# Gram-Schmidt row by two fp32r matmuls, and casts moved from VectorE to ScalarE, in the expert stage of a four-layer kernel

### What is the reference?

```python
def _L0_cond_ref(input_tensor, expert_idx, Wi, bi, Wo, bo, gamma, beta):
    ...
    h = jax.nn.gelu(jnp.einsum('bsh,bhi->bsi', input_tensor, Wi_b) + bi_b[:, None, :], approximate=False)
    o = jnp.einsum('bsi,bih->bsh', h, Wo_b) + bo_b[:, None, :]
    r = o + input_tensor
    mu = jnp.mean(r, axis=-1, keepdims=True)
    var = jnp.mean(jnp.square(r - mu), axis=-1, keepdims=True)
    y = (r - mu) * jax.lax.rsqrt(var + LN_EPS)
    return y * g_b[:, None, :] + be_b[:, None, :]

def gram_schmidt(X):
    for i in range(r):
        q = Q[:, i]
        q = q / (jnp.linalg.norm(q) + EPS)
        Q = Q.at[:, i].set(q)
        coeffs = q @ Q[:, i + 1:]
        Q = Q.at[:, i + 1:].add(-jnp.outer(q, coeffs))
    return Q
```

### What does the change do?

The Gram-Schmidt vectors get a high part (ScalarE) and a low part (VectorE) in each tile, and the row is picked by two fp32r matmuls after block 5 instead of one fp32 matmul after block 3. ScalarE casts the hidden blocks 4 to 7 to their high parts, after the last Gelu of the tile and before the normalised output, and both halves of the first matrix of the next expert. A Gelu on one column is issued ahead of the stage.

```diff
-        sel = sb("sel", [2 * R, 2, R])
+        sel = sb("sel", [2 * R, 2, R], F32R)
+        uvt_h = sb("uvt_h", [2 * R, D], F32R)
+        uvt_l = sb("uvt_l", [2 * R, D], F32R)
...
-                        if f == 3:
+                        if f == 5:
                             pe.wait_ge(s["gs_sel"], apart(pe, g + 1))
-                            pe.matmul(ps[0:2 * R, 6, 0:D], sel[:, :, :], uvt[:, :], start=True, stop=True)\
+                            pe.wait_ge(s["gs_low"], apart(pe, g + 1))
+                            pe.matmul(ps[0:2 * R, 6, 0:D], sel[:, :, :], uvt_h[:, :], start=True, stop=False)
+                            pe.matmul(ps[0:2 * R, 6, 0:D], sel[:, :, :], uvt_l[:, :], start=False, stop=True)\
                                 .then_inc(s["gs_row"], 1)
...
+            act.activation(warm[:, 0:1], k("freq"), ACT.Gelu)
             a_xhi(0)
             with act.Fori(0, E) as e:
                 g0, g1 = bounds(act, 0, e)
                 act.wait_ge(s["a_w_in"], e * 32 + 32)
-                act.wait_ge(s["a_fc2"], g0)
-                for n in (2, 3):
+                for n in range(4):
+                    if n == 2:
+                        act.wait_ge(s["a_fc2"], g0)
                     hi, _, staged = w_piece(n)
-                    act.activation(hi, staged, ACT.Copy).then_inc(s["a_w_mid"], 1)
+                    act.activation(hi, staged, ACT.Copy).then_inc(s["a_w_hi" if n < 2 else "a_w_mid"], 1)
                 with act.Fori(g0, g1) as g:
+                    act.wait_ge(s["gs_step"], g + 1)
+                    act.activation(uvt_h[:, :], uvt, ACT.Copy).then_inc(s["gs_high"], 1)
                     for f in range(FC):
...
-                        if f == 3:
+                        if f == 5:
                             act.wait_ge(s["gs_row"], g + 1)
                             act.activation(ps[0:2 * R, 7, 0:D], ps[0:2 * R, 6, 0:D], ACT.Square,
                                            accum_out=gs[:, 0:1]).then_inc(s["gs_norm2"], 1)
+                    for j in (2, 3):
+                        act.wait_ge(s["a_gelu"], g * (FC // 2) + j + 1)
+                        act.activation(hid_h[:, 2 * j:2 * j + 2, :], hid[:, 2 * j:2 * j + 2, :], ACT.Copy)\
+                            .then_inc(s["a_hi2"], 1)
                     normalise_out("a", g, g * 16)
                     a_xhi(g + 1)
...
             def a_weight(e, n):
                 hi, lo, staged = w_piece(n)
-                dve.tensor_copy(hi, staged).then_inc(s["a_w_hi"], 1)
                 dve.wait_ge(s["a_w_hi"], 2 * e + n + 1)
                 low(lo, staged, hi).then_inc(s["a_w_lo"], 1)
 
             def a_tile(g):
-                dve.wait_ge(s["gs_step"], g)
+                dve.wait_ge(s["gs_step"], g + 1)
                 gs_select(g)
                 finish("a", g, xb[:, :, :], 1e-12)
+                dve.wait_ge(s["gs_high"], g + 1)
+                low(uvt_l[:, :], uvt, uvt_h[:, :]).then_inc(s["gs_low"], 1)
                 for j in range(FC // 2):
-                    dve.wait_ge(s["a_gelu"], g * (FC // 2) + j + 1)
-                    split_hidden(j, s["a_hi"], g * (FC // 2) + j + 1, s["a_split"])
+                    if j < 2:
+                        dve.wait_ge(s["a_gelu"], g * (FC // 2) + j + 1)
+                        split_hidden(j, s["a_hi"], 2 * g + j + 1, s["a_split"])
+                    else:
+                        dve.wait_ge(s["a_hi2"], 2 * g + j - 1)
+                        f = slice(2 * j, 2 * j + 2)
+                        low(hid_l[:, f, :], hid[:, f, :], hid_h[:, f, :]).then_inc(s["a_split"], 1)
                     if j == 2:
                         gs_dot(g)
                 gs_step(g)
                 a_xlo(g + 1)
```

More of the change, by code:

```diff
@@ L146, in build @@
         out_rows = sb("out_rows", [P, CLS - 1, D], F32R)
-        warm = sb("warm", [P, 1])
+        warm = sb("warm", [P, 2])
         bk_head = sb("bk_head", [P, KC, 2])
@@ L320, in build @@
             wrap_ready emb_done emb_out
-            gs_sel gs_row gs_norm2 gs_dot gs_norm gs_step gs_done
+            gs_sel gs_high gs_low gs_row gs_norm2 gs_dot gs_norm gs_step gs_done
             m_ps m_sb m_hi_ready m_ready vblk_zero
-            a_w_in a_w_hi a_w_lo a_x_in a_xT a_xh a_xl a_xb a_fc1 a_gelu a_hi a_split a_fc2 a_res a_stat a_var
+            a_w_in a_w_hi a_w_lo a_x_in a_xT a_xh a_xl a_xb a_fc1 a_gelu a_hi a_hi2 a_split a_fc2 a_res a_stat a_var
             a_rstd a_shift a_norm a_gain a_y a_out blank_xb blank_ps raw_in raw_hi raw_lo c_filled b_w_in b_w_hi b_w_lo a_w_last a_w_mid
@@ L1203, in c_scale @@
                 last.then_inc(s["c_scaled"], 1)
-            act.activation(warm[:, :], k("freq"), ACT.Gelu)
+            act.activation(warm[:, 1:2], k("freq"), ACT.Gelu)
             act.sem_inc(s["c_gelu"], 1)
@@ L1345, in _ @@
             dve.tensor_copy(uvt[:, :], ps[0:2 * R, 4, 0:D]).then_inc(s["turned"], 1)
+            dve.wait_ge(s["turned"], 4)
+            dve.sem_inc(s["gs_step"], 1)
             dve.wait_ge(s["setup_act"], 3)
@@ L1446, in _ @@
             with dve.Fori(0, E) as e:
-                dve.wait_ge(s["a_w_in"], e * 32 + 32)
                 a_weight(e, 0)
@@ L1456, in _ @@
             dve.wait_ge(s["emb_out"], 16)
-            dve.wait_ge(s["gs_step"], n_a)
+            dve.wait_ge(s["gs_step"], n_a + 1)
             then(dve.tensor_tensor_reduce(junk[:, :], uvt[:, :], uvt[:, :], 1.0, 0.0, ALU.mult, ALU.add, gs[:, 0:1]))
```

### What did one profiled run look like?

One profiled execution on the slowest core, in us unless ns is written; L12 is line 12 of the kernel. 1 busy time (PEld: TensorE's weight loads), 2 busy tenths in 40 slices (PEclk: granted clock), 3 DMA queues, 4 the chain that ended last, 5 costly groups with the idle time before them and its releaser, 6 DMA issues.

```text
span 1748.9 us, 47889 instructions
## 1 busy us (share of the span) xinstructions
PE 1565.2 (89%) x15349; PEld 1483.3 (85%) x15350; DVE 1309.5 (75%) x2748; ACT 960.8 (55%) x1780; POOL 899.7 (51%) x794
## 2 busy tenths in 40 slices
PE   2899999999993699999999999999999999677896
PEld 1889988988892599999999999999999998567795
DVE  5888888888884577878787777778787875388865
ACT  1555455455542456565666666665656665255564
POOL 0554655555553656565656556565656562044433
PEclk9999999999996799999999999999999999799998
DMA  7321221222115424243433434343424330133321
GB/s 212 129 91 51 91 91 43 95 91 92 40 46 125 87 51 87 58 90 60 87 66 80 72 72 76 67 83 61 90 58 89 65 64 13 43 97 97 88 66 42
DMA packets 234887, 135.90 MB, mean 78 GB/s; under 512 B 155727, under 2 KB 223081, under 8 KB 234345
## 3 DMA queue, kind: packets, MB, share of 16 engines
q1 hardware_dynamic: 234857, 135.53, 33.8%
HBM read 106.64 MB, written 28.84 MB: 77 GB/s over the span
## 4 chain that ended last, share of the span: by engine, by line
PE 67%; DVE 14%; issue 9%; ACT 2%; POOL 2%; DMA 2%; SPq 1%; DVEq 1%; ACTq 0%; POOLq 0%
PE ps L354 19%; PE ps L356 16%; PE ps L355 16%; PE ps L774 5%; PE ps L645 4%; DVE ht_h L1572 3%; PE ps L748 2%; PE ps L762 2%; DVE hid_h L1360 2%; DVE ht_l L1355 1%; DVE hid_l L1355 1%; DVE stats L1368 1%; PE ps L828 1%; PE ps L688 1%; POOL rstd L1897 1%
## 5 line engine op out<-in xcount | busy, mean ns | idle before, releaser
L1355 DVE TENSOR_TENSOR hid_l<-hid,hid_h 128x512 fp32r<-128x512 f32 x319 | 251.9, 791 | 130.4 <-ACT hid_h L1089 90.5
L354 PE MATMUL ps<-xh,wc_hi 128*128 128x256 f32 x720 | 217.3, 302 | 42.3 <-DVE xl L1355 25.1
L354 PE MATMUL ps<-wc_hi,hid_h 128*128 128x256 f32 (+1 forms) x680 | 198.7, 292 | 13.7 <-DVE hid_l L1355 13.7
L356 PE MATMUL ps<-xh,wc_lo 128*128 128x256 f32 x720 | 208.4, 290 | 0.0
L355 PE MATMUL ps<-xl,wc_hi 128*128 128x256 f32 x720 | 208.2, 289 | 0.0
L354 PEld LDWEIGHTS ps<-xh,wc_hi 128*128 128x128 f32 x720 | 141.9, 197 | 66.3 <-DVE xl L1355 25.8
L1744 POOL TENSOR_TENSOR rstd<-vare,minus_half 128x2 f32<-128x2 f32 x99 | 72.3, 730 | 241.8 <-DVE vare L1377 241.8
L355 PE MATMUL ps<-wc_lo,hid_h 128*128 128x256 f32 (+1 forms) x680 | 192.4, 283 | 0.0
L356 PE MATMUL ps<-wc_hi,hid_l 128*128 128x256 f32 (+1 forms) x680 | 192.3, 283 | 0.0
L1847 POOL TENSOR_TENSOR stage<-stage,amax 128x1024 f32<-128x1024 f32 x64 | 122.1, 1908 | 115.8 <-DVE amax L1534 115.8
L1825 POOL TENSOR_TENSOR stage<-stage,maskf 128x1024 f32<-128x1024 f32 x64 | 164.8, 2596 | 3.4 <-DMA stage<-fside_Bx16xSxS 3.4
(11 more groups left out here) (274 smaller groups left out, 5110.9 us busy)
## 6 DMA issues: line engine op xcount, KB each, us to landing
stage<-fside_Bx16xSxS SPq DMA_DIRECT2D x128, 256.0 KB, 5.1
ada<-emb_dram SPq DMA_DIRECT2D x128, 128.0 KB, 2.9
xin<-x SPq DMA_DIRECT2D x144, 64.0 KB, 2.1
l_out<-yout SPq DMA_DIRECT2D x35, 256.0 KB, 2.3
shared<-l_out SPq DMA_DIRECT2D x35, 256.0 KB, 2.7
out<-stage SPq DMA_DIRECT2D x140, 64.0 KB, 2.0
stage<-L_cond_Wi SPq DMA_DIRECT2D x8, 1024.0 KB, 5.1
stage<-L_cond_Wo SPq DMA_DIRECT2D x8, 1024.0 KB, 7.6
```

What stands on the lines that cost most here:

```text
L354: pe.matmul(o, lhs[0], rhs[0], start=first, stop=False)
L356: return pe.matmul(o, lhs[1], rhs[0], start=False, stop=last)
L1355: return dve.tensor_tensor(out_t, whole, high.bitcast(F32), ALU.subtract)
```

### What were the times without the change?

| what | value |
| --- | --- |
| profiled execution: its own time, span | 1750.68 us, 1748.9 us |
| granted TensorE clock over the span | 0.963 |
| 50 to 530 us (expert stage): busy PE, DVE, ACT, POOL | 450.64, 404.75, 245.16, 265.49 of 480 us |
| ScalarE table loads in 40 to 525 us, at L1017 and at L1012 | 34 and 8, 1283 ns each |
| VectorE's cast of two hidden blocks (L1360), median | 426 ns, 136 of them |
| chain that ended last: PE, DVE | 67%, 14% of the span |

### Did it help?

New time over old: 1.012, so slower.

The changed kernel takes 1770.71 us (median of four runs, 1766.24 to 1773.09) against 1751.22 us before: a ratio of 1.012, 95% interval 1.0095 to 1.0145. It is slower, by 19.5 us.

What follows compares the result with a forecast made beforehand. Two near-equal limits: TensorE's work and the VectorE chain to the low input. Casts 1.05 us less 0.3 give 0.75; with 0.1 slack, +0.65 on some 26 tiles, +17 us; changes of expert nil: 1768 us, range 1733 to 1782.

Steps and rivals of the forecast that it cites:

- The push by the casts: Steady tile: two ScalarE casts between last Gelu and yout delay yout, GpSimd and VectorE's low input by about 1.05 us.
- The saving at the row: TensorE in each tile: two fp32r matmuls replace two fp32 passes of 0.64 us, about 0.3 us less.
- A slack of 0.1 us: Steady tile, between VectorE finishing the low input and TensorE's next first matmul: 0.1 us taken off the delay.
- the VectorE chain: Steady tile: VectorE operations ending in the next low input, lengthened by GpSimd; a limit nearly equal to TensorE's own work.
- +0.65: Each of some 26 steady tiles: 0.75 us net delay with 0.1 us of slack, +17 us in all.
- Changes of expert: Where the stage moves to the next expert: shorter and longer TensorE waits offset each other, about nil.
- a shorter wait of TensorE for the low first matrix: At a change of expert: ScalarE's early weight casts shorten TensorE's 1.7 us wait; no separate size given.
- the row's wait for a low part that comes late on VectorE: At a change of expert: row matmul waits for a low part after the statistics, VectorE held by GpSimd; no size.
- ScalarE's 42 table loads: ScalarE: the warm Gelu removes most of these 1.28 us loads, which stand in a wait with slack.
- The way to the other side: Steady tile: small operation runs ahead of GpSimd, TensorE bounds tiles at 12.6 us, about 1737 us; chance of faster 0.35.

### Why was the prediction right?

**The cause.** The forecast was slower, 1768 us, and the kernel took 1770.7 us, for the reason given. The main cause is ScalarE's two casts of hidden blocks, placed between the last Gelu and the normalised output. They start that output 1.04 us later in each tile, counted from Gelu's last pair. GpSimd's gain and offset, which begin when it is written, move back with it; VectorE's two small Gram-Schmidt operations are held until those end, and VectorE's next work, the low part of the next tile's input, is what TensorE waits for. With only those casts put back on VectorE the changed kernel took 1741.6 us, 29 us less, and its steady tile fell from 13.77 to 12.71 us. With only those casts added, the kernel before took 1792.95 us, and its steady tile rose from 12.92 to 13.98 us. With the casts kept and GpSimd's two operations cut to 2 of 256 columns it took 1737.73 us, with a tile of 12.51 us: the hold by GpSimd is the link that carries the delay. The clock of TensorE is not part of it: in the stage it was at half for 17.1 us before and 17.1 us after.

**The hold.** In the changed kernel the two operations on 64 x 1 elements take 1.23 and 1.13 us beside GpSimd's, and 0.15 and 0.21 us with GpSimd's work cut or with the chain issued ahead of it. The Trainium skill, "SBUF — State Buffer", section "Who interferes with whom", states that a VectorE instruction with two SBUF inputs contends with a GpSimd instruction that reads SBUF, and that the order of issue, not the shape of the operations, decides which of the two blocks. The traces agree: GpSimd starts 0.07 us ahead and VectorE's operation ends with it, while the chain's last update, which has one input in PSUM and one in SBUF, takes 0.48 us in all 34 tiles. (In the steady tile read, only GpSimd's cast of 0.34 us begins before that update and runs beside it, so this half of the test is the weaker one.)

**The terms.** The push by the casts was put at 1.05 us and measured 1.04. The saving at the row was put at about 0.3 us and measured 0.21. A slack of 0.1 us was counted between the low input and TensorE's start; there was none, since TensorE started 0.14 us after the low input before and 0.13 us after it now, which is the hand-over itself. In the kernel before, TensorE's first matmul of the tile came 0.23 us after its last of the tile ahead (342.11 to 342.34), where the same step is 0.12 us with GpSimd's work cut: the VectorE chain was already the limit, by 0.11 us. So a steady tile grew by 1.04 - 0.21 = 0.83 us, measured 0.85, where +0.65 was forecast: +22.2 us on 26 tiles instead of +17. That the time still came within 3 us of the forecast is partly luck: these 5 us too few and 3 us too many at the changes of expert cancelled in the main.

**Changes of expert.** They were counted as about nil, from two terms against each other, and gave back 2.9 us with the first tile. One term was a shorter wait of TensorE for the low first matrix, from ScalarE's early weight casts. That wait grew instead, from 12.2 to 14.6 us. With only the hidden casts put back on VectorE it was 8.6 us, under the 12.2 before, so the gain was there and the late hidden casts undid it and more. The other term, the row's wait for a low part that comes late on VectorE, held: 15.3 us came in place of 3.4 us for the row's selector. The intervals got shorter even so; earlier activations at the change, without table loads and with the weight casts on ScalarE, may stand against the waits, but their shares were not measured.

**Table loads.** The forecast held that ScalarE's 42 table loads stand in a wait with slack. In a steady tile that fits: the changed kernel has none in the stage, and with them gone and the hidden casts on VectorE the tile was 12.71 us, 12.92 less the 0.21 of the row, to the hundredth. No kernel without the table loads alone was run.

**The way to the other side.** The prediction gave 0.35 to a faster kernel, in which VectorE's small operation moves back by nearly as much and starts ahead of GpSimd's. It started 0.07 us behind, where it had been 0.10 us behind before; in all 34 tiles it took over 1.2 us, and the tile stayed on the long chain. The prediction had nothing that decides between the two sides by 0.07 us, so that it fell on the right one is in part luck. With the small operations issued 3 us ahead of GpSimd's, tiles took 12.5 to 13.0 us and the kernel 1746.66 us, so the other side existed.

### What carries over to other kernels?

Moving work to an engine that is idle half the time can still lengthen a tile: look at what stands behind it in that engine's order, and at what the delayed output lets start. When a tiny operation takes over 1 us, look for a GpSimd operation that ends with it; where the tiny operation sits, not how long it takes alone, decides its price (0.15 us became 1.23 here), and issuing it into a gap of GpSimd took that price away. A saving on TensorE pays only until the next input's chain is the longer one, so count the slack from hand-over to hand-over.

### What did the runs show of the hardware that was not expected?

The clock of TensorE fell at some changes of expert, in every kernel of this case. This is the view of windows of the changed kernel (start to end, length, then busy us of PE, PEld, DVE, ACT and POOL, the granted clock, and what DMA moved). No matmul ran for 2 us, and from 309.4 us the granted clock was 0.50, the 1.2 GHz level, for 3.3 us:

```profile
306.90:308.90 2.00, 0.00 (x0) 0.00 (x0) 2.00 (x4) 2.00 (x3) 0.70 (x3) 1.00 0.00 0
...
309.40:312.70 3.30, 3.30 (x18) 3.30 (x16) 3.30 (x3) 1.39 (x4) 3.30 (x2) 0.50 0.24 83
```

Matmuls there follow at 0.21 us instead of 0.12 us, so a wait of TensorE can cost more than its own length. The change did not bring this in. In the kernel before, TensorE waited 1.74 us at each of the seven changes of expert; behind five of them came such a stretch (0.50 from 105.8 to 109.2 us, for one), behind the other two the clock stayed at 1.00. The changed kernel has five such stretches too, in part at other changes. So the length of the wait alone does not tell whether the clock falls, and what does was not found. The waits at the changes of expert in these kernels are priced too low by their durations alone: with more or longer ones the stage spent 34.1 us at half clock (the changed kernel with VectorE's small operations issued ahead of GpSimd's) and 47.8 us (the kernel before with only the hidden casts moved to ScalarE), against 17.1 us before and after the change.
